# VectorE's order in the first head of a pair: the last pair's normalisation before or after two maximum pieces

## What was changed

In VectorE's `first_head(n)`, `normalise(n - 1, 0)` is issued before maximum pieces 0 and 1 instead of after them. `roots(0)` and `roots(1)` are small steps of a root that exist in some pairs only. The program of no other engine differs.

```diff
@@ -1979,12 +1979,12 @@
                             if l5 is not None:
                                 x_root(l5, k)
 
+                    if n > 0:
+                        normalise(n - 1, 0)
                     max_piece(n, 1, 0)
                     roots(0)
                     max_piece(n, 1, 1)
                     roots(1)
-                    if n > 0:
-                        normalise(n - 1, 0)
                     roots(2)
                     max_piece(n, 1, 2)
                     roots(3)
```

## What the kernel has to compute

```python
sim = jnp.einsum('bhid,bhjd->bhij', q, k) * SCALE
sim = jnp.where(causal_mask, jnp.asarray(-jnp.finfo(sim.dtype).max, sim.dtype), sim)
attn = jax.nn.softmax(sim, axis=-1)
out = jnp.einsum('bhij,bhjd->bhid', attn, v)
gates = jax.nn.sigmoid(x @ Wg)
gates = gates.transpose(0, 2, 1)[..., None]
out = gates * out
```

## The kernel as it stood

| | before |
|---|---|
| median of 3 runs | 1137.53 us (1131.24 to 1146.47) |
| the profiled execution: time, span | 1141.61 us, 1139.8 us |
| mean granted TensorE clock | 0.979 of full |
| PE busy | 1050.6 us, 92% |
| DVE busy | 820.1 us, 72% |
| ACT busy | 708.1 us, 62% |
| POOL busy | 651.2 us, 57% |

### Its profile

How to read it: one execution, slowest core, us unless ns; L and a number is a source line. 1 busy time by engine, 2 the same in 40 slices (tenths; PEclk the granted TensorE clock), 3 DMA queues, 4 the chain that set the end, 5 groups by cost and what they waited for, 6 DMA issues and landing times.

```text
span 1139.8 us, 27262 instructions
## 1 busy us (share of the span) xinstructions
PE 1050.6 (92%) x10314; PEld 897.5 (79%) x10315; DVE 820.1 (72%) x2353; ACT 708.1 (62%) x1628; POOL 651.2 (57%) x662
## 2 busy tenths in 40 slices
PE   7888998999999899999899998998889999799996
PEld 3667876788787688878678776776689999799996
DVE  5567678667858867776878898888575898366651
ACT  2376665676655667656566765567756867386862
POOL 0386655666645556755556664556916786544433
PEclk9899999999999999999999999999999999899998
DMA  5252221223432112433111232214235755665552
GB/s 169 71 122 60 72 53 41 67 53 64 106 88 52 43 47 55 90 89 89 43 46 44 51 75 66 74 47 120 68 103 150 199 168 125 170 166 161 145 139 28
DMA packets 86061, 103.08 MB, mean 90 GB/s; under 512 B 19930, under 2 KB 79194, under 8 KB 85930
## 3 DMA queue, kind: packets, MB, share of 16 engines
q1 hardware_dynamic: 68830, 81.82, 26.5%
q0 software_dynamic: 9488, 13.64, 6.4%
q10 hardware_dynamic: 7612, 5.88, 2.3%
HBM read 50.67 MB, written 12.73 MB: 56 GB/s over the span
## 4 chain that ended last, share of the span: by engine, by line
PE 62%; DVE 19%; ACT 6%; DMA 5%; issue 5%; POOL 2%; SPq 1%; ACTq 0%; DVEq 0%; POOLq 0%
PE pj_b L818 28%; PE mx_b L818 5%; PE st_b L818 4%; DVE mx_b L1637 4%; PE mx_b L848 4%; PE st_b L866 4%; PE st_b L870 4%; PE o_b L891 3%; PE o_b L895 3%; PE o_b L893 3%; DVE mx L1640 2%; PE tr_b L906 1%; POOL p_lo L728 1%; DVE mx L1646 1%; PE st_b L869 1%
## 5 line engine op out<-in xcount | busy, mean ns | idle before, releaser
L728 POOL TENSOR_TENSOR p_lo<-p,p_hi 128x512 f16<-128x512 f32 (+1 forms) x384 | 396.5, 1045 | 308.5 <-ACT p_hi L1332 306.4
L1331 ACT ACTIVATE p<-st_b 128x512 f32<-128x512 f32 (+1 forms) x384 | 207.7, 541 | 134.4 <-PE o_b L895 69.1
L1332 ACT ACTIVATE p_hi<-st_b 128x512 f16<-128x512 f32 (+1 forms) x384 | 208.6, 543 | 0.0
L1637 DVE CUSTOM_DVE_ANT_0 mx_b<-mx_b,mask_q 128x128 f32<-128x128 f32 (+3 forms) x384 | 163.8, 466 | 12.1 <-PE mx_b L848 11.9
L870 PE MATMUL st_b<-query_max,key_max 65*128 65x512 f16 (+3 forms) x512 | 158.0, 309 | 0.0
L866 PE MATMUL st_b<-query_both,key_both 128*128 128x512 f16 (+3 forms) x512 | 148.7, 310 | 4.7 <-ACT p_hi L1332 2.7
L891 PE MATMUL o_b<-v_hi,p_hi 128*128 128x65 f16 x1344 | 140.2, 195 | 8.2 <-DVE heads_out L1662 4.6
L848 PE MATMUL mx_b<-key_both,query_both 128*128 128x512 f16 (+3 forms) x512 | 126.5, 312 | 20.1 <-DVE mx L1637 11.0
L891 PEld LDWEIGHTS o_b<-v_hi,p_hi 128*128 128x128 f16 x1344 | 123.4, 98 | 23.4 <-DVE heads_out L1662 12.3
L893 PE MATMUL o_b<-v_lo,p_hi 128*128 128x64 f16 x1344 | 139.2, 193 | 0.0
L895 PE MATMUL o_b<-v_hi,p_lo 128*128 128x65 f16 x1344 | 139.1, 194 | 0.0
(11 more groups left out here) (217 smaller groups left out, 2968.3 us busy)
## 6 DMA issues: line engine op xcount, KB each, us to landing
w_raw<-in_L_ffn_w SPq DMA_DIRECT2D x60, 512.0 KB, 5.4
query_both<-cut_q_hi SPq DMA_DIRECT2D x128, 96.0 KB, 2.2
key_both<-cut_k_hi SPq DMA_DIRECT2D x64, 96.0 KB, 2.2
key_both<-cut_k_lo SPq DMA_DIRECT2D x64, 96.0 KB, 2.2
query_max<-cut_q_lo SPq DMA_DIRECT2D x64, 96.0 KB, 2.2
key_max<-cut_k_hi SPq DMA_DIRECT2D x64, 96.0 KB, 2.2
ffn_rows<-xn SPq DMA_DIRECT2D x4, 768.0 KB, 4.5
w_raw<-in_L_ffn_w ACTq DMA_DIRECT2D x4, 512.0 KB, 4.5
```

Of the source, the lines that this page charges most:

```text
L728: pool.tensor_tensor(p_lo[:, hd, at:at + w], p32[:, e % RING32, 0:w], p_hi[:, hd, at:at + w], ALU.subtract).then_inc(p_lo_done, 1)
L1331: act.activation(p32[:, e % RING32, 0:w], st_b[:, i % 2, 0:w], ACT.Exp, scale=SCALE)
L1332: act.activation(p_hi[:, hd, at:at + w], st_b[:, i % 2, 0:w], ACT.Exp, scale=SCALE).then_inc(st_free, 1)
L1637: r = dve.tensor_tensor_reduce(scores, scores, mask_q[:, 512 - w:512], 1.0, MASKED, ALU.add, ALU.max, mx[:, hd, col:col + 1])
```

## Forecast, written ahead of the run

TensorE, busy 92% of the span, was taken as the bound. Odd-pair waits of some 11 us, less about a third swallowed, leave 7; less the 2 us gain, about 5 us more: 1143 us, range 1134 to 1153 us.

## Measured

Run time went up by 0.53%.

The kernel with the change took 1148.35 us (median of 20 runs, 1144.29 to 1151.03), the kernel before 1142.88 us beside it (20 runs, 1131.24 to 1146.47). The ratio is 1.0053, with a 95% interval of 1.0039 to 1.0067: about 6 us slower, and clear of noise.

The account below looks back on a forecast made before the run.

Parts of the forecast that it names:

- The main cause: On TensorE in odd pairs, the third maximum piece waits for the first piece's maxima, delayed by the normalisation: 0.6 to 0.9 us.
- The size in one pair: At an odd pair's third maximum piece: some 0.6 us of new wait, or the whole 0.9 us where VectorE is late.
- In an even pair nothing is lost: In even pairs other products stand ahead of TensorE's third maximum piece, so the delayed maxima cost nothing.
- 16 odd pairs at 0.6 to 0.9 us: TensorE's waits at the third maximum piece, over about 16 odd pairs, make some 11 us before any is swallowed.
- The gain: The outputs' bank is handed back earlier, so TensorE's occasional first-head waits for heads_out shrink: 2 us less.
- later waits swallow a third of the cost: Later waits for ScalarE and GpSimd absorb about a third of the odd pairs' 11 us, leaving 7.
- The strongest way to the other side: Rival: heads_out waits are mostly the first head's and vanish, delayed maxima hide behind score pieces; some 8 us less; no chance given.

## Looking back

### Why the prediction came out as it did

The time was forecast as 1143 us, 5.5 us over the kernel before, in a range of 1134 to 1153 us; it was 1148.35 us beside 1142.88 us, again 5.5 us apart. The sign, the size and the range held. The kernel became slower because TensorE waits longer for VectorE to give back the two banks of the maximum pieces: its idle time ahead of these pieces rose from 20.1 to 30.0 us, and the part of it that VectorE's masked maxima ended from 11.0 to 25.6 us. But three of the steps behind the sum failed, and the clock played a part that no step had.

The heads go in 32 pairs, numbered from 0; a pair's number modulo 8 is its place. A pair's first half, in which the moved work stands, is the stretch on TensorE from the turning of its first head's maxima to that of its second's.

**The main cause held.** VectorE normalises the last outputs while TensorE's maximum pieces need their bank back, so TensorE waits. That this wait is a cost, and not only the delay of VectorE as such, was shown by putting the normalisation behind the first maximum piece: the ratio to before fell from 1.0053 to 1.0008, and the first halves in the last of the eight places went back from 13.04 to 12.17 us. The sum of the waits that VectorE's masked maxima ended is not the time lost, though: it was still 22.2 us in that kernel.

**The size in one pair held.** A new wait of some 0.6 us was forecast for a third piece that had none, and it was 0.48 us; where VectorE was already late, 0.9 us were to be added in full, and the wait went from 0.45 to 1.34 us.

**"In an even pair nothing is lost" failed.** The products ahead of the third piece were no cover in every even pair: the third piece came to wait 0.38 us in pair 18 and 0.60 us in pair 24, where it had no wait. TensorE at the third and fourth piece of pair 24, before and after:

```profile
634.35 0.77 PE L848 MATMUL mx_b<-key_both,query_both 128*128 128x512 f16 x2
```

```profile
638.18 0.90 PE L848 MATMUL mx_b<-key_both,query_both 128*128 128x512 f16 x2 [0.60 <-DVE mx L1637]
```

Where they did cover it, as in pairs 4, 12 and 20, the fourth piece was late instead. It follows at once and needs the second piece's maxima, and these pairs grew by 0.43 us each. With the change in the even pairs alone the kernel was 2.4 us slower (0.3 to 4.5). In pairs 10 and 18, which grew most (by 1.3 us), the waits are only half of it. VectorE there also computes a root in nine small steps, and in pair 18 the time above 0.17 us a step, in which GpSimd's subtractions held them, rose from 1.53 to 2.71 us; with the steps left out of both orders, these pairs lost 0.65 and 0.63 us.

**"16 odd pairs at 0.6 to 0.9 us" was too much for the real kernel.** Place 7 lost 0.89 us in three of its four pairs and 0.32 us in the last, place 1 lost 0.29 to 0.86 us, and pairs 3 and 29 lost 0.9 us; but pairs 11 and 19 lost only 0.1 us where the clock was the same, and pairs 5, 13 and 21 gained 1.5 us each. With the change in the odd pairs alone the kernel was 2.6 us slower (0.6 to 4.7), not 11.

**The gain was put to the wrong thing.** I gave the earlier hand-back of the outputs' bank 2 us. The waits for it that belonged to first heads did vanish, 5.0 us of idle time at the weight loads. But the 1.5 us that pairs 5, 13 and 21 gained each come from the small root steps: they ran less into GpSimd's subtractions, and the time they lost to them fell from 3.35 to 1.90 us in pair 21. With the steps left out of both orders, that pair lost 0.8 us by the change. I had also let later waits swallow a third of the cost. Outside the first halves only about 1 us came back at equal clock, by my estimate, and most of what reduced the cost was this offset of the steps. It belongs to where the steps land in this kernel: without them the same change cost 21.7 us, some 14 of them as waits by my estimate and the rest at a lower granted clock.

**The clock was not in the sum.** In the two profiled executions, from the second pair on, the granted clock fell three times before and once after in stretches that the other passed at full clock, at some 1.5 us each. On average it was 0.9766 over 35 runs of the kernel before and 0.9806 over the 20 runs with the change. By my estimate the change costs about 8 us at equal clock, and the clock gave back about 3.

**The strongest way to the other side**, 1130 us, needed the waits for heads_out (the outputs that VectorE normalises) to belong mostly to the first head; only 5.0 of the 12.3 us did, and the other 7.3 (7.6 after the change) were the second head's. And the delayed maxima did not hide.

That the sum came out right is luck. At equal clock I estimate 6 us for the even pairs, forecast at nothing, and 3 us for the odd ones, forecast at 11; about 1 us came back elsewhere, and the clock took the 8 us down to the measured 5.5.

### What to carry to other kernels

When an instruction is moved ahead of others that free a ring of two buffers, follow every buffer of the ring to its next writer, and measure the slack there in each kind of stage: here other products stood ahead of a piece, and it waited 0.38 or 0.60 us in some pairs, and in others the next piece did. Moving an instruction only helps if what it releases is waited for sooner than what it delays; here TensorE needed the maxima's bank first, and the outputs' bank only after another maximum piece and a score piece. And a total that comes out right is not yet an explanation: cut it by stage, since here pairs of +1.3 and -1.5 us stood in one sum, and look at the clock of both sides before putting a stage's difference down to the change.

### What the runs showed of the hardware

**VectorE's small instructions are held by GpSimd's.** In nine of the pairs VectorE computes a root in nine small steps on 128x6 elements. Of these 81 instructions in the trace before, the 43 that began with none of GpSimd's subtractions running took at most 0.17 us. Of the 38 that began while one ran, 25 took over 0.3 us, up to 1.17 us, and each of these ended within 0.03 us of the end of the subtraction. Eight that began within 0.02 us of its start were not held (0.15 to 0.17 us). VectorE's masked maxima, whose scores lie in PSUM, were not held either: those over 256 columns took 0.46 us on average whether GpSimd was busy at their start (70) or not (58). By the Trainium skill, "SBUF — State Buffer", section "SBUF: two separate sides", VectorE and GpSimd share one pair of SBUF ports under an exclusive lock, which VectorE's instructions in a two-port mode, or with two SBUF inputs against a GpSimd instruction that reads SBUF, need for their whole length. The trace agrees: the same step took 1.16 us when it began with GpSimd's subtraction running and 0.17 us when it did not. A change in VectorE's order thus moves time by where such steps land.

**The granted clock fell behind some short waits and not behind others.** In pairs 5 and 13 with the root steps left out and the normalisation first, TensorE waited 1.82 us at the third piece, and the clock was 0.50 to 0.57 over 3 to 4 us, which is its lower level of 1.2 GHz for most of them; pair 21 waited the same 1.82 us and kept the full 2.4 GHz. In pairs 19 and 27 of that kernel it fell behind a wait of 0.88 us, which pair 11 had too, without a fall. What decides between them was not tried. Each fall cost about 1.5 us, as much as the largest effect of the change in any pair. Comparing the traces of two executions without taking such stretches out would have given pair 19 a gain of 1.46 us that the change did not make.
